# Queries and keys as two fp16 halves, scores as three fp16 products, in the self-attention of a fused block

### Which function is being tuned?

```python
q  = concat([nq @ w_dq_nope, rope(nq @ w_dq_rope)])          # 96 per head
k1 = concat([ckv @ w_dk_nope, rope(x @ w_krope) / 16])       # rotated part shared by the heads
ks = concat([.., rope(..)]) of sel @ w_selk                  # 64 chosen tokens
kw = concat([.., rope(..)]) of x @ w_wink
a1 = attn(q, k1, v1, causal=True)
a2 = attn(q, ks, vs, causal=False)
a3 = attn(q, kw, vw, causal=True)
out = (g0 * a1 + g1 * a2 + g2 * a3) @ w_proj
x = x + out        # then cross-attention and a quantised feed-forward, each with a residual
```

### Which lines change?

`st` and `QK` hold an upper and a lower fp16 half of each value, in the same number of bytes. The scores take three fp16 products for each fp32 one. For the rotated parts, GpSimd sums in place, ScalarE rounds the sum to the upper half, and GpSimd subtracts for the lower half; these two last steps are placed one slot after the task. For the unrotated parts ScalarE writes the upper half (task n = 1 in one copy where there were two) and VectorE the lower half. All tasks, and `krope` and the column choice, are one slot sooner. The sums of tasks with n = 3 now use part of the tile `junk` as their room.

```diff
-        st = sb("st", [P, 2, PARTS, HCOLS])
-
-        QK = sb("QK", [DK, 2, GROUP, HCOLS])
+        sel1, sel2 = [junk[:, i, P:T].rearrange("p (a k) -> p a k", a=2) for i in range(TT)]
+
+        st = sb("st", [P, 2, PARTS, 2, HCOLS], FP16)
+
+        QK = sb("QK", [DK, 2, GROUP, 2, HCOLS], FP16)
...
-        TASK = [(g, n) for g in (2, 3, 0, 1) for n in range(4)]
-        NEXT_ROW_TASKS = 8
+        NEXT_ROW_TASKS = 7
+        TASK = [((h - NEXT_ROW_TASKS) % HEADS // 4, (h - NEXT_ROW_TASKS) % 4) for h in range(HEADS)]
         PE_STEPS = {
             1: [(-1, "heads2")], 2: [(1, "xnT")], 3: [(1, "lat")], 4: [(1, "srow")],
-            5: [(-1, "heads3")], 6: [(-1, "proj"), (1, "nT")], 7: [(1, "krope"), (1, "rank")],
+            5: [(-1, "heads3")], 6: [(-1, "proj"), (1, "nT"), (1, "krope")], 7: [(1, "rank")],
...
+        def rope_steps(h, prev, cur, nxt):
+
+            n = (h - 1) % HEADS
+            for off, step in [(1 if n >= NEXT_ROW_TASKS else 0, TASK[n])] + PE_STEPS.get(n, []):
+                if h == 0:
+                    off -= 1
+                if (step == "krope" or isinstance(step, tuple) and step[1] != 1) and {-1: prev, 0: cur, 1: nxt}[off]:
+                    yield off, step
...
+        def rope_products(r, step):
+
+            if isinstance(step, tuple) and step[1] == 3:
+                return sel1[:, :, :], sel2[:, :, :]
+            n = r * (1 + 2 * GROUPS) + (0 if step == "krope" else 1 + 2 * step[0] + step[1] // 2)
+            return rot1[:, n % 2, :, :], rot2[:, n % 2, :, :]
+
+        def rope_sums(r, step):
+
+            buf = rope_products(r, step)[0]
+            if step == "krope" or step[1] == 0:
+                return buf.rearrange("p n (u k) -> p n u k", u=TT)
+            return buf
...
-                    product(halves[:, 0, :], cut(w_kn, ALL, slice(g * P, (g + 1) * P)), cut(nT2[par], ALL, ALL))
+                    nope = bank.rearrange("p (u a k) -> p u a k", u=TT, a=2)
+                    product(nope[:, :, BASE, :], cut(w_kn, ALL, slice(g * P, (g + 1) * P)), cut(nT2[par], ALL, ALL))
                     for c in range(CT):
-                        m = product(halves[:, 1, :], cut(w_win, ALL, c, col(0)), cut(xnT2[par], ALL, c, ALL),
+                        m = product(nope[:, :, WIN, :], cut(w_win, ALL, c, col(0)), cut(xnT2[par], ALL, c, ALL),
...
-                qk = QK[:, g % 2, j, :]
-                q0, q1 = qk[:, QC:QC + P], qk[:, QC + P:QC + T]
+                upper, lower = QK[:, g % 2, j, 0, :], QK[:, g % 2, j, 1, :]
+                q0, q1 = slice(QC, QC + P), slice(QC + P, QC + T)
 
                 def add(out, left, right, start=False, stop=False):
                     return pe.matmul(out, left, right, start=start, stop=stop, skip_group_check=True)
 
-                add(S[:, 0:4 * P], q1, qk[:, KC0:KC0 + 4 * P], start=True)
+                def three(out, q, k, start=False):
+                    add(out, upper[:, q], upper[:, k], start=start)
+                    add(out, upper[:, q], lower[:, k])
+                    add(out, lower[:, q], upper[:, k])
+
+                three(S[:, 0:4 * P], q1, slice(KC0, KC0 + 4 * P), start=True)
                 add(S[:, 2 * P:4 * P], identb[:, :], maskb[:, :], stop=True)
 
-                add(S[:, 4 * P:4 * P + KEEP], q1, qk[:, SC0:SC0 + KEEP], start=True)
-                add(S[:, 4 * P + KEEP:7 * P], q0, qk[:, SC0:SC0 + KEEP + 2 * P])
+                three(S[:, 4 * P:4 * P + KEEP], q1, slice(SC0, SC0 + KEEP), start=True)
+                three(S[:, 4 * P + KEEP:7 * P], q0, slice(SC0, SC0 + KEEP + 2 * P))
...
-                    act.activation(keys(st[:, gg, 0, :], BASE), by_tile(halves[:, 0, :]), ACT.Copy, scale=1.0 / WSCALE)
-                    copy(keys(st[:, gg, 0, :], WIN), by_tile(halves[:, 1, :]), s_copy, scale=1.0 / WSCALE)
+                    copy(st[:, gg, 0, 0, KC0:KC0 + 4 * P], bank, s_copy, scale=1.0 / WSCALE)
...
+            def rope_upper(r, step):
+
+                k = nth_product(step)
+                s_rot.wait_ge(act, r, k + 1)
+                if step == "krope":
+                    s_group[0].wait_ge(act, r, 0)
+                elif step[1] == 0:
+                    s_group[step[0] % 2].wait_ge(act, r, GDMA * (step[0] // 2))
+                copy(rope_halves(step, 0), rope_sums(r, step), s_ru)
...
+                    for off, step in rope_steps(h, prev, cur, nxt):
+                        rope_upper(c + off, step)
...
+            def rope_sum(r, step):
 
                 k = nth_product(step)
                 s_mul.wait_ge(pool, r, k + 1)
-                if at is None:
-                    base = step == "krope"
-                    out = st[:, gg, 1:3, KC0:KC0 + 4 * P].rearrange("p n (u a k) -> p n u a k", u=TT, a=2)
-                    out = out[:, :, :, BASE if base else WIN, :]
-                    first, second = [t[:, k % 2, :, :].rearrange("p n (u k) -> p n u k", u=TT) for t in (rot1, rot2)]
-                else:
-                    out = st[:, gg, 1:3, at:at + width]
-                    first, second = [t[:, k % 2, :, 0:width] for t in (rot1, rot2)]
-                pool.tensor_tensor(out, first, second, ALU.add).then_inc(s_rot.sem, 1)
+                first, second = rope_products(r, step)
+                pool.tensor_tensor(first, first, second, ALU.add).then_inc(s_rot.sem, 1)
+
+            def rope_lower(r, step):
+
+                s_ru.wait_ge(pool, r, nth_product(step) + 1)
+                pool.tensor_tensor(rope_halves(step, 1), rope_sums(r, step), rope_halves(step, 0), ALU.subtract)\
+                    .then_inc(s_rl.sem, 1)
...
                         lowers(c - 1, HEADS - 1)
+                    for off, step in rope_steps(h, prev, cur, nxt):
+                        rope_lower(c + off, step)
...
-                s_rot.wait_ge(dve, r, max(k - 1, 0))
+
+                s_rl.wait_ge(dve, r, k - 1 if step == (0, 2) else k - 2)
+                first, second = rope_products(r, step)
...
+            def nope_lowers(r, g, n):
+
+                bank = step_bank(r, (g, n))
+                upper, lower = st[:, g % 2, 0, 0, :], st[:, g % 2, 0, 1, :]
+                s_copy.wait_ge(dve, r, 3 * g + {1: 1, 3: 3}[n])
+                if n == 1:
+                    at, end = KC0, KC0 + 4 * P
+                    dve.scalar_tensor_tensor(lower[:, at:end], bank, 1.0 / WSCALE, upper[:, at:end],
+                                             ALU.mult, ALU.subtract).then_inc(s_nl.sem, 1)
+                if n == 3:
+                    dve.scalar_tensor_tensor(lower[:, QC:QC + T], bank[:, 0:T], DK ** -0.5 / WSCALE, upper[:, QC:QC + T],
+                                             ALU.mult, ALU.subtract)
+                    dve.scalar_tensor_tensor(lower[:, SC0:SC0 + KEEP], bank[:, T:T + KEEP], 1.0 / WSCALE,
+                                             upper[:, SC0:SC0 + KEEP], ALU.mult, ALU.subtract).then_inc(s_nl.sem, 1)
...
                     if cur:
                         maxima(c, h)
                     for r, step in steps:
+                        if step == TASK[h] and step[1] in (1, 3):
+                            nope_lowers(r, *step)
```

More of the change, by code:

```diff
@@ L209, in self_attention @@
                  "PT": PT[:, :, :, :].rearrange("p a b c -> p (a b c)").bitcast(F32),
-                 "st0": st[:, 0, :, :].rearrange("p a b -> p (a b)"),
-                 "st1": st[:, 1, :, :].rearrange("p a b -> p (a b)")}
+                 "st0": st[:, 0, :, :, :].rearrange("p a b c -> p (a b c)").bitcast(F32),
+                 "st1": st[:, 1, :, :, :].rearrange("p a b c -> p (a b c)").bitcast(F32)}
         to_halve = []
@@ L226, in self_attention @@
         WEIGHTS_NEEDED = {"krope": 1, (0, 0): 2, (0, 1): 3, (0, 2): 4, (0, 3): 5, "value2": 6, "value0": 7, "value4": 8, "proj": 10}
-        HALVED_IN = {6: (0, 2), 8: (2, 4), 9: (4, 5), 10: (5, 7), 11: (7, 8), 12: (8, 10)}
+        HALVED_IN = {5: (0, 2), 7: (2, 4), 8: (4, 5), 9: (5, 7), 10: (7, 8), 11: (8, 10)}
         s_w = signal("setup", 0)
@@ L264, in self_attention @@
         s_mul = signal("rope_products", 1 + GROUPS * 3)
-        s_rot = signal("rope_done", 1 + GROUPS * 3, first=1)
-        s_copy = signal("nope_copied", GROUPS * 3)
+        s_rot = signal("rope_summed", 1 + GROUPS * 3)
+        s_ru = signal("rope_upper", 1 + GROUPS * 3)
+        s_rl = signal("rope_lower", 1 + GROUPS * 3, first=1)
+        s_copy = signal("nope_upper", GROUPS * 3)
+        s_nl = signal("nope_lower", GROUPS * 2)
         s_group = [signal("even_group", 2 * GDMA, first=1), signal("odd_group", 2 * GDMA, first=1)]
@@ L349, in bank_read @@
                 if n in (1, 3):
-                    s_copy.wait_ge(eng, r, 3 * g + {1: 1, 3: 3}[n])
+                    s_nl.wait_ge(eng, r, 2 * g + {1: 1, 3: 2}[n])
         def periods(eng, period):
@@ L393, in by_tile, with rope_halves @@
             return cols.rearrange("p (u k) -> p u k", u=TT)
+        def rope_steps(h, prev, cur, nxt):
[5 more added lines that the diff above has]
```

(71 more changed lines are left out.)

### Where does the old version spend its time?

How to read it: one execution, slowest core, us unless ns; L and a number is a source line. 1 busy time by engine, 2 the same in 40 slices (tenths; PEclk the granted TensorE clock), 3 DMA queues, 4 the chain that set the end, 5 groups by cost and what they waited for, 6 DMA issues and landing times. The chain is left out here.

```text
span 1831.8 us, 46561 instructions
## 1 busy us (share of the span) xinstructions
PE 1572.9 (86%) x17582; PEld 1201.8 (66%) x17582; DVE 1390.8 (76%) x3295; ACT 1280.0 (70%) x3076; POOL 930.2 (51%) x679
## 2 busy tenths in 40 slices
PE   3899999999999999999999999847989977975049
PEld 2567677676776776776767777635878766864048
DVE  4778788787788887887887877635989754588876
ACT  2677878778778778787787787734878854586443
POOL 1456666566566666665665666534666630032410
PEclk7899999999999999999999999976989988998569
DMA  5488999899989899889899899855676853355524
GB/s 181 98 186 178 186 187 182 192 187 180 191 178 189 189 180 197 181 182 193 186 182 195 172 189 191 181 142 132 143 152 156 161 117 110 125 187 201 196 86 127
DMA packets 641391, 309.88 MB, mean 169 GB/s; under 512 B 580496, under 2 KB 593808, under 8 KB 640784
## 3 DMA queue, kind: packets, MB, share of 16 engines
q1 hardware_dynamic: 641168, 306.90, 76.0%
HBM read 50.69 MB, written 33.55 MB: 46 GB/s over the span
## 5 line engine op out<-in xcount | busy, mean ns | idle before, releaser
L895 POOL TENSOR_TENSOR PH<-Pr,PH 128x896 f16<-128x896 f32 x256 | 483.6, 1889 | 118.8 <-ACT PH L718 118.8
L821 ACT ACTIVATE Pr<-ps,nmax 128x256 f32<-128x256 f32 (+2 forms) x1536 | 453.1, 404 | 110.6 <-DVE nmax L1088 110.0
L651 PE MATMUL ps<-QK 96*128 96x512 f32 (+2 forms) x1536 | 496.4, 440 | 5.2 <-ACT Pr L821 3.8
L876 POOL TENSOR_TENSOR st<-rot 128x512 f32<-128x512 f32 (+1 forms) x208 | 211.8, 1018 | 360.3 <-DVE rot L1005 360.3
L651 PEld LDWEIGHTS ps<-QK 96*128 96x128 f32 x1536 | 213.2, 192 | 99.3 <-issue 86.4
L718 ACT ACTIVATE PH<-Pr 128x896 f16<-128x896 f32 x256 | 243.3, 950 | 38.3 <-DMA PT<-PH 25.0
L1084 DVE TENSOR_REDUCE nmax<-ps 128x2 f32<-128x512 f32 x256 | 175.0, 684 | 57.1 <-PE ps L651 57.1
L679 PE MATMUL ps<-V_upper,PT 128*128 128x33 f16 x2048 | 168.7, 178 | 19.3 <-DMA PT<-PH 19.2
L679 PEld LDWEIGHTS ps<-V_upper,PT 128*128 128x128 f16 x2048 | 162.1, 97 | 29.6 <-issue 24.9
L682 PE MATMUL ps<-V_upper,PT 128*128 128x33 f16 x2048 | 168.5, 178 | 0.0
L680 PE MATMUL ps<-V_lower,PT 128*128 128x32 f16 x2048 | 168.4, 177 | 0.0
(11 more groups left out here) (310 smaller groups left out, 4588.3 us busy)
## 6 DMA issues: line engine op xcount, KB each, us to landing
QK<-st SPq DMA_DIRECT2D x768, 104.0 KB, 2.2
u_scratch<-ubuf SPq DMA_DIRECT2D x16, 768.0 KB, 3.8
ubuf<-u_scratch SPq DMA_DIRECT2D x16, 768.0 KB, 5.7
PT<-PH SPq DMA_TRANSPOSE x288, 4.2
xin<-in_x SPq DMA_DIRECT2D x16, 256.0 KB, 3.5
x_residual<-in_x SPq DMA_DIRECT2D x16, 256.0 KB, 3.4
x_scratch<-x_residual SPq DMA_DIRECT2D x16, 256.0 KB, 2.7
x<-x_scratch SPq DMA_DIRECT2D x16, 256.0 KB, 3.0
```

What stands on the lines that cost most here:

```text
L651: return pe.matmul(out, left, right, start=start, stop=stop, skip_group_check=True)
L821: m = act.activation(out, src, ACT.Exp, bias=nmax[:, h % 2, c:c + 1])
L876: pool.tensor_tensor(out, first, second, ALU.add).then_inc(s_rot.sem, 1)
L895: pool.tensor_tensor(both[:, 1, :], Pr[:, h % 2, :], both[:, 0, :], ALU.subtract)\
```

### What were the times without the change?

| | before |
|---|---|
| time, median of 3 | 1831.51 us |
| time of the profiled execution | 1833.58 us |
| its span | 1831.8 us |
| mean granted TensorE clock | 0.928 |
| TensorE matmul busy | 1572.9 us (86%) |
| VectorE busy | 1390.8 us (76%) |
| ScalarE busy | 1280.0 us (70%) |
| GpSimd busy | 930.2 us (51%) |

### Did it help?

The edit cost 2.2% of the run time.

The kernel after takes 1872.88 us (median of 4 runs, 1871.44 to 1878.07) against 1830.25 us for the kernel before on the same chip: a ratio of 1.0222, 95% interval [1.0203, 1.0241]. It is slower by 42.6 us, and the loss lies in self-attention: in the profiled executions, whose spans differ by 37.9 us, ScalarE starts on the last upper half of the probabilities at 1251 us where it started at 1211 us.

What follows compares the result with a forecast made beforehand. TensorE was taken to bound self-attention: shedding about 0.46 us of a 4.49 us slot gives 118 us over 256 heads; a slot of about 4.23 us keeps some 67, hence 1765 us, range 1722 to 1808.

Steps and rivals of the forecast that it cites:

- TensorE bounds the stretch: Self-attention, 700 to 900 us: TensorE busy 97%, VectorE 82%, ScalarE 78%, GpSimd 63%, at full clock; one head's slot 4.49 us.
- three fp16 products take 0.46 us less a head than fp32: TensorE's scores: 0.86 to 0.66 us for 512 columns, 0.76 to 0.50 for 384; about 0.46 us shed a head.
- The next floor: Attention slot: TensorE would come to 4.0 us, with four engines ending within 0.4 us of each other.
- Half of the 118 us: TensorE's saving at 256 heads is 118 us; some 67 us kept, with a slot of about 4.23 us.
- VectorE, ScalarE and GpSimd would fill 4.0, 3.9 and 3.6 us of a slot: Added work a head: VectorE's lower halves 0.33 us, ScalarE's rope uppers about 0.37, GpSimd's subtractions 0.83.
- The rival named for slower: ScalarE, in order, waits for GpSimd's sum, delaying exponentials; its 3.9 us become 4.57, about 1852 us; slower had chance 0.09.
- One slot of room for the new handoff: Rotated halves pass GpSimd to ScalarE to GpSimd; moving the tasks gives this handoff one slot of room.

### Why was the prediction wrong: the saving was real, the slot couldn't take it?

The main cause in one sentence: TensorE's shorter scores left it waiting for transposed probabilities and for PSUM banks, and many of the longer waits were followed by a stretch at half clock, so that the change without its added work took 1835.7 us, as before (ratio 1.0005 [0.9988, 1.0021]), and VectorE's added lower halves put 37 us on top. Where the time went is measured; why the waits add up to just this much is shown only in part.

- TensorE bounds the stretch, and three fp16 products take 0.46 us less a head than fp32. The work shrank as said: 0.86 to 0.65 us and 0.76 to 0.50 us, measured in the timeline. That it bounds the stretch held for the kernel before only: it was 97% busy there, and 88% in the kernel after.
- The next floor was placed at 4.0 us a slot, by the busy times of four engines. This is the step that failed. The transfers weren't among them: issuing isn't counted as busy, and the forecast says nothing of them. The 12 transfers that move the queries and keys of four heads keep the one queue, in one burst, for 7.5 to 9 us, near two slots, with the transposes of the probabilities behind them. In the kernel before, TensorE waited 2.5 us for transposes in 800 us; with shorter scores and no added work it waited 53.8 us. Dealing the 12 transfers of the changed kernel out over three slots, with nothing else altered, brought it from 1873 to 1837 us; most of that came through the clock (18 us in 800 at half clock for 61). The queue is not full, though: without the added work it waited 127 us in 800 for GpSimd's halves of the probabilities, so it is the burst's place ahead of a transpose that costs. Nor is it the whole floor: without the added work, the transfers dealt out over two slots gave 1817.8 us, only 18 us less. The share of the transfer engines, 0.90 in the very row that gave the four engines' times, is another 4.04 us a slot that the sum left out; whether it bounds anything wasn't tested.
- Half of the 118 us would be kept, which allows 0.23 us a slot for waits above the floor of 4.0 us. None was kept: the slot was 4.68 us. Per head, 0.47 us were shed, 0.45 us came as idle time, and about 0.2 us as work at a lower clock. The clock was no term of the sum at all. From 300 to 1100 us it was 1.00 before and 0.95 to 0.97 after. One wait of 2.1 us was followed by 3 us at 0.52 and 3 us at 0.91; one of 2.9 us by about 6 us at 0.50.
- With the added work, VectorE, ScalarE and GpSimd would fill 4.0, 3.9 and 3.6 us of a slot. The sizes were right (3.9, 3.9 and 3.5 us a head, and each new piece was near its estimate: 684 ns for 512 columns on VectorE where 750 were taken, 615 for 600 on ScalarE, 1160 for at most 1270 on GpSimd). The price wasn't in the totals. ScalarE's and GpSimd's share, 0.33 and 0.72 us a head, was free: with only VectorE's part of the added work kept, the kernel took 1873.4 us, as with all of it. VectorE's part, a third of a microsecond a head, cost 37 us when it was put onto the kernel without any added work.
- PSUM banks were never mentioned. VectorE now reads a task's bank after ScalarE did, and behind its own maxima of the scores. The products of the shared rotated key, moved one slot sooner, fell onto the bank of the row's last task and waited 2.11 us a row. Leaving out VectorE's lower half of that task, one of eight and 0.63 us of its time (419 and 214 ns), gave 1849.4 us, 23 us less; keeping that one and leaving out the other seven gave 1846.6 us, with the wait still 1.9 us long. The shares don't add up to 37 us, so the held bank is the dearest single place and not all of it.
- The rival named for slower, ScalarE waiting 0.9 us for GpSimd's sum in three slots of four, gave the right side (1852 us) by a mechanism that wasn't there: ScalarE waited for a sum once a row, 26.7 us in 800, and taking that handoff out left the time at 1873.4 us. That its side came true is luck.
- One slot of room for the new handoff, given by moving the tasks, was right as far as it goes: the handoff cost nothing, though the move brought the shared key onto the held bank. With the tasks back in their old slots the kernel took 2101.1 us, its transfer queue waiting 193.5 us in 800 for GpSimd's lower halves.

Still open: how the 37 us divide between the seven other banks and VectorE's time, what moving the tasks costs by itself, and what holds the kernel with shorter scores and no added work above 1713 us (1831 less the 118 shed).

### What carries over to other kernels?

When the bounding engine is to get faster, look for the next floor beyond the engines' busy times: the time for which an in-order transfer queue is taken by a burst, against the slots that its consumers can wait. A second reader of a PSUM bank lengthens the hold by that engine's whole order, so see which step takes the bank next before moving steps. And put a price on TensorE's waits with the clock after them: where half clock followed a gap of 2 to 3 us, it cost 1.7 to 3 us more, about the gap again. How often it follows has to be read from the trace: it was 9 of 11 such waits in the kernel after and 2 of 10 with its transfers dealt out.

### What did the runs show of the hardware that wasn't expected?

- The granted clock fell to 0.50 to 0.52 right after two of TensorE's waits, of 2.1 and 2.9 us, and was back within 6 to 8 us. The length of the wait doesn't settle it: of the waits of 2.1 us ahead of the shared key, 9 of 11 were followed by half clock in the kernel after, and 2 of 10 in the same kernel with its transfers dealt out. The kernel before, with waits of up to 1.4 us, had none.
- VectorE's operation of 64 columns took 214 ns with one source in PSUM and 1174 ns with both sources in SBUF while GpSimd was working; for 256 columns it was 419 and 1348 ns. The Trainium skill, page "SBUF — State Buffer", section "Who interferes with whom", has a VectorE instruction with two SBUF inputs contend with a GpSimd instruction that reads SBUF, over a pair of ports that it calls an exclusive lock. These durations agree: their excess, 0.75, 0.93 and 0.96 us for 512, 256 and 64 columns, doesn't grow with the width, and all 40 of the operations of 64 columns end within 0.1 us of the end of a GpSimd operation.
- Two SBUF sources aren't the only such case: the choice of columns on VectorE, an operation of two columns with one SBUF source, went from 170 ns in the kernel before to 1068 ns in the kernel after, where it falls inside one of GpSimd's operations of 1887 ns and ends with it. Which resource they share isn't shown.
